# Graph convolution with residual and layer norm over eight cores: earlier first gathers, last groups at once, centred weights

### What does this kernel compute?

```python
def _layernorm(x, axis=-1, eps=1e-05):
    m = jnp.mean(x, axis=axis, keepdims=True)
    v = jnp.var(x, axis=axis, keepdims=True)
    return (x - m) / jnp.sqrt(v + eps)

def reference(x, adj, L0_gnn_W, L0_gnn_b):
    a_hat = adj + jnp.eye(adj.shape[0], dtype=adj.dtype)
    dinv = jnp.sum(a_hat, axis=1) ** (-0.5)
    a_norm = dinv[:, None] * a_hat * dinv[None, :]
    support = x @ L0_gnn_W.T + L0_gnn_b
    return _layernorm(x + a_norm @ support, axis=-1)
```

### What does the change do?

The first gathers wait for the list of window 4 and not of window 5. In the stream, at batch 10, VectorE subtracts from W and b their means over the 128 outputs; ahead of the base it subtracts from x its row means. So each output row has mean zero before the layer norm, `shift` goes, and a variance is a mean of squares: ScalarE makes it for pairs 0 and 2 (Square with a sum), VectorE for pairs 1 and 3 (bn_stats), and each engine scales its own pairs. Group 11 is scaled ahead of the sums of group 12 and multiplied ahead of the support of group 12. Two warming matmuls stand where there were three.

```diff
--- before.py
+++ after.py
@@ -38,11 +38,12 @@
 BOUND = (1, 3, 4, 6, 8, 9)
 GROUPS = 13
 ALL_GROUPS = TILES
-FIRST_GATHER = 5
+FIRST_GATHER = 4
 
 OWN_LOAD = (8, 12, 16, 20)
 OWN_ADD = (11, 15, 19, 23)
 DVE_ZEROES = 4
+CENTRE_AT = 10
 DVE_TILES = 6
 VC = DVE_TILES * P
 H = 4
@@ -57,7 +58,9 @@
 EPS = 1e-5
 PAIRS = OT // 2
 BANK = 512
-WARM = 3
+WARM = 2
+
+AT_ONCE = GROUPS - 2
 
 
 def build_program():
@@ -119,17 +122,21 @@
         own_dinv = sb("own_dinv", [P, OT])
         own_root = sb("own_root", [P, OT])
         own_eps = sb("own_eps", [P, OT])
+        w_mean = sb("w_mean", [P, 1])
+        bias_mean = sb("bias_mean", [P, 1])
+        x_mean = sb("x_mean", [P, OT])
         stats = sb("stats", [P, OT, 6])
         mean_var = sb("mean_var", [P, OT, 2])
         var_eps = sb("var_eps", [P, OT])
         rstd = sb("rstd", [P, OT])
-        shift = sb("shift", [P, OT])
         extra_parts = sb("extra_parts", [P, H + 1])
         extra_deg = sb("extra_deg", [P, 1])
         extra_dinv = sb("extra_dinv", [P, 1])
 
 
         slot_hot = own_support
+
+        squares = own_support[:, 0:PAIRS]
         own_x_t = junk[:].rearrange("p k i -> p (k i)").bitcast(F32)
 
         flat = c_ring[:].rearrange("p c k i -> p (c k i)")
@@ -207,7 +214,11 @@
         extra_s_ready = sem("extra_s_ready")
         extra_done = sem("extra_done")
         out_done = sem("out_done")
-        shift_ready = sem("shift_ready")
+        meaned = sem("meaned")
+        centred = sem("centred")
+        x_meaned = sem("x_meaned")
+        x_centred = sem("x_centred")
+        squared = sem("squared")
         stats_ready = sem("stats_ready")
         var_ready = sem("var_ready")
         eps_added = sem("eps_added")
@@ -283,10 +294,7 @@
                                  own_cols[n * B * P:(n + 1) * B * P].rearrange("(k p) i -> p k i", p=P))\
                       .then_inc(own_in[n], 16)
             for q in range(PAIRS):
-                if q < PAIRS - 1:
-                    sp.wait_ge(normed_a, q + 1)
-                else:
-                    sp.wait_ge(normed_v, 1)
+                sp.wait_ge(normed_v if q % 2 else normed_a, q // 2 + 1)
                 sp.dma_start(out[q * 2 * P:(q + 1) * 2 * P].rearrange("(r p) f -> p r f", p=P),
                              base[:, 2 * q:2 * q + 2]).then_inc(stored, 16)
             sp.wait_ge(stored, PAIRS * 16)
@@ -412,11 +420,17 @@
                 copy_x(g)
                 sum_part(g, 2)
                 sum_part(g, 3)
-            for q in range(PAIRS - 1):
-                act.wait_ge(shift_ready, q + 1)
+
+            for q in range(0, PAIRS, 2):
+                act.wait_ge(out_done, q + 1)
                 for r in (2 * q, 2 * q + 1):
-                    done = nc.scalar.activation(base[:, r], own_rows(r), ACT.Identity, bias=shift[:, r:r + 1],
-                                                scale=rstd[:, r:r + 1])
+                    done = nc.scalar.activation(squares[:, q + r % 2], own_rows(r), ACT.Square, scale=F ** -0.5,
+                                                accum_out=mean_var[:, r, 1:2])
+                done.then_inc(squared, 1)
+            for q in range(0, PAIRS, 2):
+                act.wait_ge(rstd_ready, q + 1)
+                for r in (2 * q, 2 * q + 1):
+                    done = nc.scalar.activation(base[:, r], own_rows(r), ACT.Copy, scale=rstd[:, r:r + 1])
                 done.then_inc(normed_a, 1)
 
         @block.vector
@@ -469,6 +483,22 @@
                 if n >= 1:
                     dve.wait_ge(own_added, n)
                 nc.vector.tensor_tensor(own_sum[:], own_sum[:], tiles[:, :, 0:VC], ALU.add).then_inc(own_added, 1)
+
+            def centre():
+
+                dve.wait_ge(const_in, 32)
+                dve.wait_ge(base_in, 16)
+                nc.vector.tensor_reduce(w_mean[:], w_t[:], AX_X, ALU.add).then_inc(meaned, 1)
+                nc.vector.tensor_reduce(bias_mean[:], bias[:], AX_X, ALU.add).then_inc(meaned, 1)
+                nc.vector.tensor_reduce(x_mean[:], base[:], AX_X, ALU.add).then_inc(x_meaned, 1)
+                dve.wait_ge(meaned, 2)
+                nc.vector.tensor_scalar(w_mean[:], w_mean[:], 1.0 / F, None, ALU.mult).then_inc(meaned, 1)
+                nc.vector.tensor_scalar(bias_mean[:], bias_mean[:], 1.0 / F, None, ALU.mult).then_inc(meaned, 1)
+                dve.wait_ge(x_meaned, 1)
+                nc.vector.tensor_scalar(x_mean[:], x_mean[:], 1.0 / F, None, ALU.mult).then_inc(x_meaned, 1)
+                dve.wait_ge(meaned, 4)
+                nc.vector.tensor_scalar(w_t[:], w_t[:], w_mean[:], None, ALU.subtract).then_inc(centred, 1)
+                nc.vector.tensor_scalar(bias[:], bias[:], bias_mean[:], None, ALU.subtract).then_inc(centred, 1)
 
             for k in range(DVE_ZEROES):
                 nc.vector.memset(a_ring[:, k], 0.0).then_inc(ring_zeroed, 1)
@@ -484,6 +514,8 @@
                         number(w)
                     if step == 3:
                         list_rows(w)
+                if b == CENTRE_AT:
+                    centre()
                 if b in OWN_ADD:
                     n = OWN_ADD.index(b)
                     dve.wait_ge(own_in[n], 16)
@@ -500,7 +532,7 @@
             list_rows(W - 1)
 
             def own_supports():
-                dve.wait_ge(const_in, 32)
+                dve.wait_ge(centred, 2)
                 for n in range(2):
                     dve.wait_ge(own_sup_done, n + 1)
                     half = slice(n * OT // 2, (n + 1) * OT // 2)
@@ -518,6 +550,10 @@
                                         ALU.mult).then_inc(own_s_ready, 1)
                 dve.wait_ge(own_scales, 2)
                 dve.wait_ge(own_turned, 2)
+                dve.wait_ge(x_meaned, 2)
+                nc.vector.tensor_tensor(base[:], base[:], x_mean[:].unsqueeze(2).to_broadcast([P, OT, F]), ALU.subtract)\
+                  .then_inc(x_centred, 1)
+                dve.wait_ge(x_centred, 1)
                 nc.vector.tensor_tensor(base[:], base[:], own_root[:].unsqueeze(2).to_broadcast([P, OT, F]), ALU.mult)\
                   .then_inc(x_scaled, 1)
                 dve.wait_ge(x_scaled, 1)
@@ -574,12 +610,14 @@
                 dve.wait_ge(extra_done, g + 1)
 
             for g in range(GROUPS):
+                if g > AT_ONCE:
+                    scale(g - 1)
                 sum_part(g, 0)
                 sum_part(g, 1)
                 if g == 0:
                     own_supports()
                     own_base()
-                else:
+                elif g <= AT_ONCE:
                     scale(g - 1)
                 sum_part(g, 2)
                 add_bias(g)
@@ -589,38 +627,37 @@
                 add_parts(g)
             scale(GROUPS - 1)
 
-            def bank_stats(q):
+            def bank_var(q):
                 dve.wait_ge(out_done, q + 1)
                 for r in (2 * q, 2 * q + 1):
                     nc.vector.bn_stats(stats[:, r], own_rows(r)).then_inc(stats_ready, 1)
-
-            def bank_var(q):
+                for r in (2 * q, 2 * q + 1):
+                    dve.wait_ge(stats_ready, r - q)
+                    nc.vector.bn_aggr(mean_var[:, r], stats[:, r]).then_inc(var_ready, 1)
+
+            def add_eps(q):
                 pair = slice(2 * q, 2 * q + 2)
-                for r in (2 * q, 2 * q + 1):
-                    dve.wait_ge(stats_ready, r + 1)
-                    nc.vector.bn_aggr(mean_var[:, r], stats[:, r]).then_inc(var_ready, 1)
-                dve.wait_ge(var_ready, pair.stop)
+                if q % 2:
+                    dve.wait_ge(var_ready, q + 1)
+                else:
+                    dve.wait_ge(squared, q // 2 + 1)
                 nc.vector.tensor_tensor(var_eps[:, pair], mean_var[:, pair, 1], own_eps[:, pair], ALU.add)\
                   .then_inc(eps_added, 1)
 
-            def bank_shift(q):
+            def norm(q):
                 pair = slice(2 * q, 2 * q + 2)
                 dve.wait_ge(rstd_ready, q + 1)
-                nc.vector.scalar_tensor_tensor(shift[:, pair], mean_var[:, pair, 0], -1.0, rstd[:, pair],
-                                               ALU.mult, ALU.mult).then_inc(shift_ready, 1)
-
-            bank_stats(0)
-            for q in range(PAIRS):
-                if q + 1 < PAIRS:
-                    bank_stats(q + 1)
-                bank_var(q)
-                if q >= 1:
-                    bank_shift(q - 1)
-            dve.wait_ge(rstd_ready, PAIRS)
-            for r in (OT - 2, OT - 1):
-                done = nc.vector.tensor_scalar(base[:, r], own_rows(r), mean_var[:, r, 0:1], rstd[:, r:r + 1],
-                                               ALU.subtract, ALU.mult)
-            done.then_inc(normed_v, 1)
+                nc.vector.tensor_tensor(base[:, pair], ps_out[:, q * BANK:q * BANK + 2 * F].rearrange("p (r f) -> p r f", f=F),
+                                        rstd[:, pair].unsqueeze(2).to_broadcast([P, 2, F]), ALU.mult).then_inc(normed_v, 1)
+
+            bank_var(1)
```

(14 more changed lines are left out.)

### Where does the old version spend its time?

One profiled execution on the slowest core, in us unless ns is written; L12 is line 12 of the kernel. 1 busy time (PEld: TensorE's weight loads), 2 busy tenths in 40 slices (PEclk: granted clock), 3 DMA queues, 4 the chain that ended last, 5 costly groups with the idle time before them and its releaser, 6 DMA issues.

```text
span 326.1 us, 3232 instructions; the slowest of 8 cores (319.9 to 326.1 us)
## 1 busy us (share of the span) xinstructions
PE 170.5 (52%) x864; PEld 160.9 (49%) x864; DVE 162.8 (50%) x239; ACT 131.2 (40%) x238; POOL 95.9 (29%) x109
## 2 busy tenths in 40 slices
PE   0560668688878997338070826345171723414280
PEld 0560668688878997326070825335170722414260
DVE  6750749596959982466242333423234323333642
ACT  0770557373637811343242332423243333333612
POOL 8930000000000028764515244150615334100012
PEclk9999999999999999999767567595856657555785
DMA  6999999999999609999999999999999999999502
GB/s 180 314 285 295 315 320 324 311 347 334 315 329 302 238 0 258 302 356 319 315 337 321 354 337 328 336 308 358 327 332 335 337 334 335 348 307 366 212 0 64
DMA packets 16919, 95.67 MB, mean 293 GB/s; under 512 B 1848, under 2 KB 4152, under 8 KB 6840
## 3 DMA queue, kind: packets, MB, share of 16 engines
q0 software_dynamic: 9360, 60.67, 55.5%
q1 hardware_dynamic: 7536, 34.74, 33.3%
HBM read 96.40 MB, written 0.52 MB: 297 GB/s over the span
## 4 chain that ended last, share of the span: by engine, by line
DMA 70%; issue 10%; PE 7%; DVE 4%; ACT 3%; POOL 1%; SPq 1%; another core or an unknown queue 1%; POOLq 0%; DVEq 0%; ACTq 0%
DMA a_ring<-rest,row_at 46%; DMA c_ring<-own_t 24%; PE ps_out L700 3%; ACT junk L390 2%; PE ps_idx L648 2%; DVE own_sum L471 1%; PE ps_turn L745 1%; PE ps_sup L712 1%; POOL t_ring L327 1%; ACT a_ring L400 1%; POOL a_ring L338 0%; ACT L390 0%; DVE group_hot L456 0%; DVE base L521 0%
## 5 line engine op out<-in xcount | busy, mean ns | idle before, releaser
L529 DVE TENSOR_REDUCE parts<-a_ring 128x1 f32<-128x960 f32 (+1 forms) x52 | 59.0, 1137 | 105.2 <-DMA a_ring<-rest,row_at 99.2
L400 ACT ACTIVATE a_ring<-a_ring 128x1120 f32<-128x1120 f32 (+1 forms) x52 | 58.4, 1122 | 111.0 <-DMA a_ring<-rest,row_at 111.0
L390 ACT ACTIVATE junk<-c_ring 128x1024 bf16<-128x1024 f32 x56 | 58.7, 1049 | 44.1 <-DMA c_ring<-own_t 44.0
L653 PE MATMUL ps_out<-one,c_ring 128*128 128x1 f32 x224 | 51.1, 351 | 34.1 <-DMA c_ring<-own_t 34.1
L653 PEld LDWEIGHTS ps_out<-one,c_ring 128*128 128x128 f32 x224 | 50.2, 330 | 35.0 <-issue 35.0
L471 DVE TENSOR_TENSOR own_sum<-own_sum,c_ring 128x1536 f32<-128x1536 f32 x28 | 49.1, 1754 | 30.3 <-DMA c_ring<-own_t 29.5
L327 POOL DMA_INDIRECT t_ring<-own_t,row_at x13 | 13.6, 1047 | 169.1 <-DVE row_at L465 100.9
L338 POOL DMA_INDIRECT a_ring<-rest,row_at x52 | 52.5, 1009 | 17.3 <-issue 12.4
L700 PE MATMUL ps_out<-support,t_ring 128*128 128x128 f32 x208 | 43.4, 397 | 0.6 <-DVE support L546 0.6
L700 PEld LDWEIGHTS ps_out<-support,t_ring 128*128 128x128 f32 x208 | 42.5, 310 | 1.3 <-issue 1.3
L708 PE MATMUL ps_turn<-ident,a_ring 128*128 128x128 f32 x13 | 5.1, 390 | 55.2 <-DMA a_ring<-rest,row_at 45.4
(11 more groups left out here) (77 smaller groups left out, 131.3 us busy)
## 6 DMA issues: line engine op xcount, KB each, us to landing
c_ring<-own_t SPq DMA_DIRECT2D x28, 1024.0 KB, 12.0
own_block<-own_cols SPq DMA_DIRECT2D x4, 1024.0 KB, 15.0
a_ring<-rest,row_at POOLq DMA_INDIRECT x52, 36.3
base<-x_own SPq DMA_DIRECT2D x1, 512.0 KB, 16.4
out<-base SPq DMA_DIRECT2D x4, 128.0 KB, 1.9
t_ring<-own_t,row_at POOLq DMA_INDIRECT x13, 30.7
w_t_sb<-w_t SPq DMA_DIRECT2D x1, 64.0 KB, 8.5
bias<-b SPq DMA_DIRECT2D x1, 64.0 KB, 9.8
```

Of the source, the lines that this page charges most:

```text
L390: nc.scalar.activation(junk[:, k % 2], c_tile(k), ACT.Abs, accum_out=col_abs[:, k:k + 1])\
L400: nc.scalar.activation(share, share, ACT.Copy, accum_out=parts[:, g, H + h:H + h + 1])\
L529: nc.vector.tensor_reduce(parts[:, g, h:h + 1], a_part(g, h)[:, START[h]:START[h] + V_COLS[h]], AX_X, ALU.add)\
L653: done = nc.tensor.matmul(ps_own_deg[:, r:r + 1], tile[:, r * P:(r + 1) * P], one[:], start=False, stop=last and r == tiles[-1])
```

### How fast was the old version?

| | |
|---|---|
| time, median of 3 runs | 328.81 us (328.41 to 330.12) |
| time of the profiled execution | 327.74 us |
| its span, slowest core (core 1) | 326.1 us (all cores 319.9 to 326.1) |
| busy share of PE, DVE, ACT, POOL | 52%, 50%, 40%, 29% |
| bytes moved by DMA, mean rate | 95.67 MB, 293 GB/s |
| queue q0, software_dynamic (the gathers) | 60.67 MB, 55.5% of 16 engines |
| rate from 150 to 300 us, core 1 | 332 GB/s, DMA share 0.99 |
| chain that ended last | DMA 70%, issue 10%, PE 7%, DVE 4%, ACT 3% |

### What was expected?

The prediction took the kernel to be bound by its transfers (DMA 70% of the chain of waits) and summed 328.8 - 10.5 + 0.5 - 2.0 - 0.7 = 316.1 us, with a range of 312.5 to 320.5 us.

### Faster or slower?

New time over old: 0.9607, so faster.

The changed kernel takes 316.27 us (median of 4 runs, 315.42 to 317.48) against 329.32 us (4 runs) for the kernel before: ratio 0.9607, 95% interval 0.9564 to 0.9651. That is 13.05 us less. The profiled execution took 315.42 us; its slowest core (core 7) has a span of 313.8 us, its fastest 308.8 us.

The account below looks back on a forecast made before the run.

Parts of the forecast that it names:

- The width of the hole: Behind the stream, 110 to 125 us: gathers starting at about 107 us close the hole of idle transfers, -10.5 us.
- The gathers queued for the three groups that the ring holds: After the stream: three groups of 4.67 MB take about 42 us at 332 GB/s, keeping the queue full beyond 150 us.
- The gathers delay the last stream batches: End of the stream: sharing the transfers delays the last batches by perhaps 3 us, which the queue of gathers covers.
- The last multiply behind the warming matmuls: Kernel end: with group 11 multiplied earlier and two warming matmuls, TensorE is free when the support is, -2 us.
- The clock in the shorter warming: Kernel end, part of the way to about 331 us: a falling clock doubles the 1.95 us last multiply; slower: chance 0.03.
- The layer norm: Kernel end: statistics split between ScalarE and VectorE, and no shift, bring -0.7 us.
- The centring: Some 3 us of VectorE work in the stream and 1.3 us ahead of base, mostly beside DMA waits: +0.5 us.

### Why was the prediction right in its sum, and which steps were mis-sized?

The main cause of the gain is that 11 us in which no transfer ran are filled. The kernel is bound by its transfers. Behind the stream, the first part of the kernel in which each core loads its block of the adjacency, the transfer engines of the slowest core stood idle for 11.3 us (shares 0.37, 0.00 and 0.37 in three stretches of 5 us) because the first gather waited for a late list. With the one constant of that wait changed and nothing else, the kernel took 315.82 us beside 326.83 us for the kernel before, 11.0 us less, and the same stretches had shares of 0.98, 1.00 and 0.99. With everything changed but that constant it took 325.34 us, 1.5 us less, with the idle time of about 11 us back.

- **The width of the hole, put at 10.5 us.** Measured 11.0 us. The step that an idle stretch of the binding resource is worth its full width held, since the rate behind it did not fall: 332 GB/s from 150 to 300 us before and from 150 to 290 us after. The stretches of the trace gave 11.3 us, and the prediction took less without a reason.
- **The gathers queued for the three groups that the ring holds keep the transfers busy until the first sums free it.** Held: the transfer share is 1.00 from 125 to 150 us and from 150 to 290 us. Even with the gathers another list earlier, at 88.7 us, where the last stream batch was taken up 16 us later and the final list written 13 us later, the transfer share stayed at 0.98 to 1.00 and the time did not grow (312.82 us, ratio 0.9576 with an interval that holds the changed kernel's). That run also shows the limit: with no idle time left, 18 us of earlier start did not bring a second gain like the first.
- **The gathers delay the last stream batches by perhaps 3 us.** Mis-sized: 0.8 us, and the final list, at 127.59 us, was not late at all (127.66 us before). VectorE and TensorE set the pace there: they were busy 4.9 and 4.4 to 4.5 us of the 5 us from 110 to 115 us in both kernels, and VectorE began the sums of the last two batches at 114.24 us before and at 114.21 us after, so the arrival of the batch was not what the list waited for. The mechanism itself exists, as the run with still earlier gathers shows: six stream batches took 20.4 us to land, against 9.5 us for the same six in the changed kernel. The Trainium skill, "DMA: Bandwidth & Descriptors", section "SWDGE vs HWDGE vs iDMA", says that inside each DMA engine the software and the hardware queues feed different internal queues and the engine takes them in turn. By that rule gathers slow the stream without adding to the total; the traces agree with it, with 20.4 us a batch at 331 to 339 GB/s in all.
- **The last multiply behind the warming matmuls, put at 2.0 us.** Half of this step failed. It held that with group 11 multiplied earlier and two warming matmuls TensorE is free when the last support is, so that the wait between them is gained. The wait did go, from 2.36 us to 0.19 us on the slowest cores and to 0.14 to 0.19 us on all. But the prediction did not ask whether the support would be ready as early as before. The multiply of group 11, 3.75 us on the slowest core, now stands on TensorE ahead of the support product of group 12, and VectorE's last sum waited 2.21 us for that product although its data had landed. From the last gathered packet to the scaled support it took 3.11 us before and 5.37 us after on the slowest cores, so there nearly all of the gain was given back; in the mean of the eight cores it was 3.77 and 5.07 us. With the old order and three warming matmuls put back it was 3.85 us, and the whole way from the last packet to the last normalized pair 11.85 us, against 10.71 and 10.61 us in two traces of the changed kernel. So order and warming are worth 1.1 to 1.2 us, not 2.0 us. The times cannot tell this term alone: that kernel took 314.68 us, ratio 0.9620, beside 0.9595 and 0.9607 for the changed kernel. They do bear out the sum: all that is not the earlier gathers brought 1.5 us (interval 0.9 to 2.9 us) where this term, the layer norm and the centring were put at 2.2 us together.
- **The clock in the shorter warming, named only as the way to a slower kernel.** It happened in part. With everything changed but the earlier gathers, the last multiply of the slowest core took 3.75 us at a granted clock of 0.51, against 1.95 us at 1.00 in the kernel before, and so took back 1.8 us of the gain at the end on the core that sets the time. With no warming it was 3.45 to 3.76 us on all eight cores and the kernel took 1.3 us more (313.09 us beside 311.76 us). So two warming matmuls keep the fast clock for the last multiply on most cores, not on all.
- **The layer norm, put at 0.7 us.** From the start of the last multiply to the last normalized pair it fell from 6.38 to 5.39 us where the multiply was as fast as before, with the old order and three warming matmuls: 0.99 us.
- **The centring, put at +0.5 us.** In the stream it is 2.3 us of VectorE from 54.8 to 57.1 us, ahead of the base one subtraction of 1.22 us, and DMA is busy 1.00 to 1.01 around both. Neither was measured alone, so that it costs 0.5 us, or anything, is not shown; the final list comes no later than before.

The whole, 316.27 us, is 0.2 us from the 316.1 us forecast. That closeness is partly luck: the hole was put 0.5 us too small and the rest 0.7 us too large, and the kernel before stood at 329.32 us with its fourth run, not at the 328.8 us from which the forecast was added up.

### What carries over to other kernels?

In a kernel bound by transfers, look for slices in which they stand still: such a hole is worth its width if what fills it can wait in a buffer until it is used, and once it is filled an earlier start brings nothing comparable. Work that fills it may delay the transfers it runs beside; that costs nothing as long as other work, here the making of the last list, or a queue of loads already issued covers it. Warming matmuls belong into time in which TensorE waits anyway, close enough to the work they serve; where they stand between a ready operand and its multiply, the trace shows the wait, but read the duration of the multiply in every core too before taking them away. And where work is moved out of the way of a last step, look at what now waits behind it: here the multiply that was moved forward delayed the operand of the last one by about half of what the move gained. Measure the end of a kernel from a point that the change cannot move, such as the last transfer.

### What did the runs show of the hardware beyond what was expected?

- GpSimd takes longer to issue gathers in the stream. The mean of the first eight indirect issues was 1.11 us in the kernel before, with the stream over, and 1.50 to 1.68 us in the changed kernel's cores; single ones took 1.89 us against 1.00 us. VectorE was busy 4.1 to 4.9 us of each 5 us from 105 to 120 us there, and stream batches were still landing. Which of these slows the issue, if either does, was not tested.
- TensorE's two clock levels, 1.2 and 2.4 GHz, show as 3.75 us (granted clock 0.50 in the kernel without warming) and 1.95 us (1.00 in the kernel before) for the same 16 matmuls. In the kernel without warming TensorE had stood idle for 3.16 us ahead of them on the slowest core. With two warming matmuls many cores had 1.41 to 1.50 us of idle time ahead of them, and the multiply then took 2.02 us; on others the warming ended just as the multiply began, which then took 1.99 to 2.49 us; two cores with 2.58 and 2.65 us of idle time had 3.10 and 3.65 us. One core with only 1.19 us had 3.75 us and another with 1.17 us had 2.02 us, both behind warming matmuls that had themselves run at the slow level (3.75 and 3.42 us), so the idle time alone does not decide it. The Trainium skill, "TensorE: Matmul & The Clock Gate", Part 1, section "What's actually happening", puts it so: "the default state is throttled, and activity releases the throttle." The traces agree, with 3.45 to 3.76 us on all eight cores without warming and 2.02 us on six of the eight in the changed kernel run beside it.
